# Reordering matmuls, mirror transposes, copies and a selection step in a nearest-neighbour message-passing kernel

## Chip, cores and metric

The kernel runs on one core of one Trainium2 chip. The metric is the device time of one execution in microseconds (us), given as the median of the runs shown. The profile is of one execution of its own; its times are counted from the start of its span.

## Reference

For each of two batches, the reference takes a context `xyz` of 512 dimensions by 512 points and finds, for each point, the 8 points at the smallest squared distance (itself among them). Four residual blocks then mix the 256 features of each point with those of its 8 neighbours:

```
sq  = sum(xyz * xyz, axis=1)
d2  = sq[:, :, None] + sq[:, None, :] - 2.0 * einsum('bdn,bdm->bnm', xyz, xyz)
_, idx = top_k(-d2, 8)
for i in range(4):
    p = leaky_relu(points, 0.01)
    g = gather(p, idx)                                # 8 neighbours of each point
    c = einsum('oi,bin->bon', w_center[i], p)
    gn = einsum('oi,bikn->bokn', w_neighbor[i], g)
    points = (c + gn.sum(axis=2)) / 9.0 + points
```

In this call the same array stands for both weights: it has two layers, block 0 uses the first, and blocks 1 to 3 the second (an index beyond the end is clamped). So one product with the weights serves the point and its neighbours, and the sum over neighbours and the point itself is a product with a 512x512 matrix of zeros and counts, called `mix` here.

## Kernel before, in words

Every fp32 operand of a large product is split in two fp32r parts, a head (a rounded copy, made by ScalarE, ACT in the profile) and a tail (the difference, made by VectorE, DVE, or in part by GpSimd, POOL). A product is then a sum of two or three fp32r matmuls on TensorE (PE).

Selection, per batch b: the Gram matrix of 512x512 is accumulated in four PSUM banks, one per row tile r of 128 points, over four chunks c of 128 dimensions. Only the upper blocks are computed (row tile r has 512 - 128r columns; `gram_tiles`, line 387, three matmuls for each c and r). When a row tile is complete, ACT copies its blocks right of the diagonal to SBUF (`upper`, line 198), and PE transposes them into the lower blocks of the later row tiles (`mirror(b, r)`, line 402: r transposes into row tile r; it first waits until the upper copies of row tiles 0 to r, at most three of them, are made). `column_norms` (line 408) spreads the squared norms over all partitions, `half_norms` (line 209) copies them. For each row tile, `choose(b, r)` on DVE subtracts the norms (line 311; for two row tiles of batch 1 ACT copies the row, line 205, and POOL subtracts, line 158), finds the top 8 (line 316) and replaces them by a large negative number (line 321). `mix_tile(b, r)` transposes that on PE with bf16 matmuls (lines 418 and 421), and `mix_copy(b, r)` on ACT (line 213) turns it into a quarter of `mix`. The two PSUM banks of a batch's mixing tiles alternate, so `mix_tile(b, r)` for r of 2 or 3 waits for the copy of tile r - 2.

A block, per batch: `t_product` (line 427) multiplies the activations by the weights: `t_start` takes the head products of the first two row tiles, `t_rest` the rest; `t_heads` (ACT, line 234) and `t_tails` (DVE, line 330) split the result; `mixed` (line 454) multiplies it by `mix` (for each of two feature tiles four tail matmuls, then four head matmuls); `update` (DVE, lines 337, 301 and 343) adds it to the features, applies the leaky ReLU, and subtracts the head, which ACT makes (`act_heads`, line 241). `first_act_heads` and `first_act` (ACT, lines 229 and 224) and `first_tails` (POOL, line 170) do the same for the input of block 0.

The order of each engine's work is written out by hand, one instruction list for each engine, with waits on semaphores between engines. An engine that waits holds up all that follows on its list. PE's list (lines 463 to 528) runs the Gram chunks of batch 0, then those of batch 1 with the mirrors and mixing tiles of batch 0 between them, then block 0 with the mixing tiles of batch 1 between its products, then blocks 1 to 3.

Of the kernel before, what the change touches and what calls it, by code (L numbers as in the profile page):

```python
# [11 lines left out]
def knn_message_passing(nc, x_dram, ctx_dram, wt_dram, out_dram):  # L12
    P = 128
    B, D, N = x_dram.shape
# [5 lines left out]
    CT, NT, DT = C // P, N // P, D // P  # L20
# [20 lines left out]
    with ctx:  # L41
        def sb(name, shape, dt=FP32):
            return ctx.enter_context(nc.sbuf_tensor(name, shape, dt))
# [13 lines left out]
        mix = sb("mix", [P, B, NT, N], FP32R)  # L57
# [7 lines left out]
        t_head = sb("t_head", [P, B, NT, D], FP32R)  # L65
        t_tail = sb("t_tail", [P, B, NT, D], FP32R)
# [13 lines left out]
        u_ps = [bank[4:6], bank[6:8]]  # L80
# [35 lines left out]
        u_done = [sem(f"u_done{b}") for b in range(B)]  # L116
# [68 lines left out]
        @block.scalar  # L185
        def _(se):
            def xyz_heads(b, tiles):
                for c in tiles:
                    se.wait_ge(xyz_loaded[b][c], 16)
                    se.activation(xyz_head[:, b, c, :], xyz[:, b, c, :], ACT.Copy).then_inc(xyz_head_ready[b], 1)  # L190

            def square(b, c):
                se.activation(squares[:, b, c, :], xyz[:, b, c, :], ACT.Square).then_inc(squares_ready[b], 1)  # L193

            def upper(b, r):

                se.wait_ge(gram_done[b], r + 1)
                se.activation(gram2[:, b, r, (r + 1) * P:N], gram[b][r][:, (r + 1) * P:N],  # L198
                              ACT.Copy).then_inc(upper_copied[b], 1)

            def rows(b):

                for r in POOL_ROWS[b]:
                    se.wait_ge(mirror_done[b], r)
                    se.activation(rank[:, b, r, :], gram[b][r][:, :], ACT.Copy).then_inc(row_copied[b], 1)

            def half_norms(b):
                se.wait_ge(norms_done[b], 1)
                se.activation(norms[:, b, :], norms_ps[b][:, :], ACT.Copy, scale=0.5).then_inc(norms_copied[b], 1)  # L209

            def mix_copy(b, r):
                se.wait_ge(mixt_done, b * NT + r + 1)
                se.activation(mix[:, b, :, r * P:(r + 1) * P],  # L213
                              mixt_ps[b][r % 2][:, :].rearrange("p (m n) -> p m n", m=NT),
                              ACT.Relu, bias=margin[:, :], scale=TAKEN_SCALE).then_inc(mix_copied, 1)

            def wt_heads():
                se.wait_ge(wt_loaded, 16)
                for k in range(NW):
                    se.activation(wt_head[:, k, :, :], wt[:, k, :, :], ACT.Copy).then_inc(wt_head_ready, 1)  # L220

            def first_act(b):
                for t in range(DT):
                    se.activation(act[:, b, t, :], feat[:, b, t, :], ACT.Prelu, alpha=SLOPE).then_inc(act_ready[b], 1)  # L224

            def first_act_heads(b):
                se.wait_ge(x_loaded[b], 16)
                for t in range(DT):
                    se.activation(act_head[:, b, t, :], feat[:, b, t, :], ACT.Prelu, alpha=SLOPE).then_inc(act_head_ready[b], 1)  # L229

            def t_heads(b, k):
                for h in range(H):
                    se.wait_ge(t_done[b], made(k, H, h + 1))
                    se.activation(t_head[:, b, h:NT:H, :], t_ps[b][h][:, :].rearrange("p (j o) -> p j o", j=TPB),  # L234
                                  ACT.Copy).then_inc(t_head_ready[b], 1)

            def act_heads(b, k):

                for t in range(DT):
                    se.wait_ge(feat_ready[b], made(k, DT, t + 1))  # L240
                    se.activation(act_head[:, b, t, :], feat[:, b, t, :], ACT.Prelu, alpha=SLOPE).then_inc(act_head_ready[b], 1)  # L241

            xyz_heads(0, [0, 1])
            square(0, 0)
            xyz_heads(0, [2])
            square(0, 1)
            xyz_heads(0, [3])
            square(0, 2)
            square(0, 3)
            xyz_heads(1, range(CT))  # L250
            half_norms(0)
            upper(0, 0)
            square(1, 0)
            upper(0, 1)
            square(1, 1)
            upper(0, 2)
            square(1, 2)
            square(1, 3)
            wt_heads()
            first_act_heads(0)  # L260
            se.wait_ge(consts_ready, 5)
            mix_copy(0, 0)
            first_act(0)
            first_act_heads(1)
            mix_copy(0, 1)
            first_act(1)
            half_norms(1)
            upper(1, 0)
            upper(1, 1)
            upper(1, 2)  # L270
            mix_copy(0, 2)
            rows(1)
            mix_copy(0, 3)
            t_heads(0, FIRST)
            t_heads(1, FIRST)
            for r in range(NT):
                mix_copy(1, r)
            act_heads(0, FIRST)
            act_heads(1, FIRST)
            for k in range(1, LAST):  # L280
                t_heads(0, k)
                t_heads(1, k)
                act_heads(0, k)
                act_heads(1, k)
            t_heads(0, LAST)
            t_heads(1, LAST)

        @block.vector
        def _(ve):
# [33 lines left out]
            def choose(b, r):  # L323
                find_top(b, r)
                take_out(b, r)

            def t_tails(b, k):
                for h in range(H):
                    ve.wait_ge(t_head_ready[b], made(k, H, h + 1))
                    ve.tensor_tensor(t_tail[:, b, h:NT:H, :], t_ps[b][h][:, :].rearrange("p (j o) -> p j o", j=TPB),  # L330
                                     t_head[:, b, h:NT:H, :].bitcast(FP32), ALU.subtract).then_inc(t_tail_ready[b], 1)
# [33 lines left out]
            choose(1, 1)  # L365
            t_tails(0, FIRST)
            choose(1, 2)
            t_tails(1, FIRST)
            choose(1, 3)
            update(0, FIRST, 1)  # L370
            update(1, FIRST, 1)
            for k in range(1, LAST):
# [11 lines left out]
        def _(pe):  # L384
# [7 lines left out]
            def gram_tiles(b, c, tiles=range(NT)):  # L392
                pe.wait_ge(xyz_tail_ready[b], c + 1)
                for r in tiles:
                    for i in range(3):
                        gram_part(b, c, r, i)

            def mirror(b, r):

                pe.wait_ge(upper_copied[b], min(r + 1, NT - 1))  # L400
                for q in range(r):
                    tr = pe.transpose(gram[b][r][:, q * P:(q + 1) * P], gram2[:, b, q, r * P:(r + 1) * P],  # L402
                                      ident[:, :])
                tr.then_inc(mirror_done[b], 1)
# [30 lines left out]
            def t_start(b, k, layer):  # L435
                pe.wait_ge(act_head_ready[b], made(k, DT, DT))
                for m in range(H):
                    products(b, layer, m, OF_HEADS, True, False)
# [8 lines left out]
            def t_product(b, k, layer):  # L447
                t_start(b, k, layer)
                t_rest(b, k, layer)

            def mixed(b, t, cols, ps):
                for part in (t_tail, t_head):
                    for m in range(NT):
                        mm = pe.matmul(ps[:, cols], part[:, b, m, t * P:(t + 1) * P], mix[:, b, m, cols],  # L454
                                       start=(part is t_tail and m == 0), stop=(part is t_head and m == NT - 1))
                mm.then_inc(u_done[b], 1)

            def u_product(b, k):
                pe.wait_ge(t_tail_ready[b], made(k, H, H))
# [14 lines left out]
            gram_tiles(0, 2)  # L474
            pe.wait_ge(consts_ready, 5)
            column_norms(0)
            gram_tiles(0, 3, [0, 1, 2])
            mirror(0, 1)
            gram_tiles(0, 3, [3])
            gram_tiles(1, 0, [0])  # L480
            mirror(0, 2)
            gram_tiles(1, 0, [1])
            mirror(0, 3)
            gram_tiles(1, 0, [2])
            pe.wait_ge(norms_copied[0], 1)
            gram_tiles(1, 0, [3])
            gram_tiles(1, 1)
# [2 lines left out]
            mix_tile(0, 1)  # L490
            pe.wait_ge(ve_rank_ready[0], 3)
            column_norms(1)
            gram_tiles(1, 3, [0, 1, 2])
            mirror(1, 1)
            gram_tiles(1, 3, [3])
            mirror(1, 2)
            mix_tile(0, 2)
            mirror(1, 3)
            pe.wait_ge(wt_tail_ready, 1)
            pe.wait_ge(ve_rank_ready[0], NT)  # L500
            pe.wait_ge(norms_copied[1], 1)
            t_start(0, FIRST, 0)
            mix_tile(0, 3)
            t_rest(0, FIRST, 0)
            pe.wait_ge(mix_copied, NT)
# [4 lines left out]
            pe.wait_ge(t_tail_ready[0], H)  # L510
            mixed(0, 0, slice(0, N), u_ps[0][0])
            mix_tile(1, 2)
            mixed(0, 1, slice(0, N), u_ps[0][1])
            mix_tile(1, 3)
            pe.wait_ge(mix_copied, 2 * NT)
            u_product(1, FIRST)
            pe.wait_ge(wt_tail_ready, NW)
# [30 lines left out]
```

## Time and profile before

| what | value |
|---|---|
| device time, median of 3 runs | 85.94 us |
| the runs | 86.57, 85.94, 85.11 us |
| device time of the profiled execution | 85.73 us |
| its span | 83.8 us |
| granted TensorE clock | 1.0 |

The span is what the profile shows of that execution; 1.93 us of its device time lie outside it. PEld is TensorE's weight load, which overlaps PE's matmuls. In a timeline row the first number is the start of the first instruction, the second the time until the end of the last; a bracket gives the idle time of the engine before it and what ended that. Matmuls overlap, so two of them that run one after the other start closer together than either one lasts.

### The profile page before, as it was taken

How to read it: one execution, taken by the hardware profiler on the slowest of the kernel's cores; microseconds unless marked ns; L12 is line 12 of the kernel's file. 1: busy time of each engine (PE TensorE's matmuls, PEld its weight loads, DVE VectorE, ACT ScalarE, POOL GpSimd, SP SyncE). 2: the span in 40 equal slices, each digit the busy share in tenths (PEclk: the TensorE clock that was granted, in tenths of full speed). 3: DMA queues.
4: the chain of work that ended last, by engine and by line, in shares of the span. 5: the costliest groups of instructions: out<-in, count | busy, mean ns of one | idle time of the engine just before them, and what ended most of it. 6: DMA issues, size and time to landing. Idle time of an engine off the chain costs nothing.

```text
span 83.8 us, 1247 instructions
## 1 busy us (share of the span) xinstructions
PE 78.1 (93%) x487; PEld 67.9 (81%) x487; DVE 60.1 (72%) x99; ACT 40.8 (49%) x73; POOL 15.6 (19%) x23
## 2 busy tenths in 40 slices
PE   4999997999959999979999999999999999999980
PEld 1399976999749999747899988899988899988880
DVE  1057898999239799926999479999279999463450
ACT  6359959939976629523337403338223337240000
POOL 6100002995992970000000000000000000000000
PEclk9999999999999999999999999999999999999999
DMA  1999980000000000000000000000000000001433
GB/s 34 316 336 368 387 300 10 0 8 0 0 0 0 0 0 4 0 8 0 0 4 0 0 0 0 0 8 0 0 0 0 0 0 0 0 0 57 180 147 125
DMA packets 2950, 4.80 MB, mean 57 GB/s; under 512 B 256, under 2 KB 1024, under 8 KB 2944
## 3 DMA queue, kind: packets, MB, share of 16 engines
q1 hardware_dynamic: 2944, 4.72, 16.0%
q8 instruction: 4, 0.07, 0.3%
q14 instruction: 2, 0.02, 0.1%
HBM read 3.67 MB, written 1.05 MB: 56 GB/s over the span
## 4 chain that ended last, share of the span: by engine, by line
PE 87%; ACT 9%; DVE 1%; issue 1%; ACTq 0%
PE bank L454 36%; PE bank L427 28%; PE bank L387 14%; PE bank L465 4%; ACT act L224 2%; ACT mix L213 2%; PE bank L402 2%; PE bank L418 2%; ACT gram L198 2%; ACT act_head L229 1%; PE bank L408 1%; ACT squares L193 1%; ACT norms L209 1%; PE bank L421 0%; DVE feat L349 0%
## 5 line engine op out<-in xcount | busy, mean ns | idle before, releaser
L454 PE MATMUL bank<-mix,t_tail 128*128 128x512 f32 (+2 forms) x68 | 17.9, 385 | 0.8 <-ACT mix L213 0.8
L454 PE MATMUL bank<-mix,t_head 128*128 128x512 f32 (+2 forms) x68 | 17.5, 380 | 0.0
L427 PE MATMUL bank<-wt_tail,act_head 128*128 128x256 f32 x64 | 16.5, 285 | 0.0
L427 PE MATMUL bank<-wt_head,act_head 128*128 128x256 f32 x64 | 16.4, 283 | 0.0
L241 ACT ACTIVATE act_head<-feat 128x512 fp32r<-128x512 f32 x12 | 7.6, 632 | 16.8 <-DVE feat L337 16.8
L454 PEld LDWEIGHTS bank<-mix,t_tail 128*128 128x128 f32 x68 | 12.1, 188 | 3.0 <-ACT mix L213 1.0
L454 PEld LDWEIGHTS bank<-mix,t_head 128*128 128x128 f32 x68 | 12.5, 188 | 2.4
L330 DVE TENSOR_TENSOR t_tail<-bank,t_head 128x512 fp32r<-128x512 f32 x16 | 11.0, 690 | 4.8 <-ACT t_head L234 4.6
L234 ACT ACTIVATE t_head<-bank 128x512 fp32r<-128x512 f32 x16 | 9.4, 596 | 7.7 <-PE bank L427 6.8
L427 PEld LDWEIGHTS bank<-wt_tail,act_head 128*128 128x128 f32 x64 | 12.2, 191 | 0.2
L427 PEld LDWEIGHTS bank<-wt_head,act_head 128*128 128x128 f32 x64 | 12.2, 191 | 0.1
L427 PE MATMUL bank<-wt_head,act_tail 128*128 128x256 f32 x64 | 11.7, 284 | 0.0
L387 PE MATMUL bank<-xyz_head 128*128 128x512 f32 (+3 forms) x32 | 11.5, 378 | 0.0
L387 PE MATMUL bank<-xyz_tail,xyz_head 128*128 128x512 f32 (+3 forms) x32 | 10.4, 326 | 0.0
L343 DVE TENSOR_TENSOR act_tail<-act,act_head 128x512 fp32r<-128x512 f32 x12 | 8.3, 692 | 2.7 <-ACT act_head L241 2.2
L387 PE MATMUL bank<-xyz_head,xyz_tail 128*128 128x512 f32 (+3 forms) x32 | 10.2, 322 | 0.0
L427 PEld LDWEIGHTS bank<-wt_head,act_tail 128*128 128x128 f32 x64 | 9.4, 192 | 0.0
L337 DVE SCALAR_TENSOR_TENSOR feat<-bank,feat 128x512 f32<-128x512 f32 x12 | 8.2, 685 | 1.0 <-PE bank L454 1.0
L301 DVE SCALAR_TENSOR_TENSOR act<-feat 128x512 f32<-128x512 f32 x12 | 8.3, 693 | 0.4
L293 DVE TENSOR_TENSOR xyz_tail<-xyz,xyz_head 128x512 fp32r<-128x512 f32 x8 | 5.2, 687 | 4.3 <-ACT xyz_head L190 4.3
L213 ACT ACTIVATE mix<-bank,margin 128x512 fp32r<-128x512 f32 x8 | 5.4, 686 | 5.2 <-PE bank L418 3.7
L387 PEld LDWEIGHTS bank<-xyz_head 128*128 128x128 f32 x32 | 6.6, 209 | 1.4 <-ACT xyz_head L190 0.6
(44 smaller groups left out, 89.1 us busy)
## 6 DMA issues: line engine op xcount, KB each, us to landing
xyz<-ctx_dram SPq DMA_DIRECT2D x8, 256.0 KB, 4.7
feat<-x_dram SPq DMA_DIRECT2D x2, 512.0 KB, 7.7
out_dram<-feat SPq DMA_DIRECT2D x3, 256.0 KB, 2.0
wt<-wt_dram SPq DMA_DIRECT2D x1, 512.0 KB, 6.5
out_dram<-feat SPq DMA_DIRECT2D x1, 192.0 KB, 1.9
out_dram<-feat SPq DMA_DIRECT2D x1, 64.0 KB, 1.6
```

Of the source, the lines that this page charges most:

```text
L213: se.activation(mix[:, b, :, r * P:(r + 1) * P], mixt_ps[b][r % 2][:, :].rearrange("p (m n) -> p m n", m=NT), ACT.Relu, bias=margin[:, :], ...
L234: se.activation(t_head[:, b, h:NT:H, :], t_ps[b][h][:, :].rearrange("p (j o) -> p j o", j=TPB), ACT.Copy).then_inc(t_head_ready[b], 1)
L241: se.activation(act_head[:, b, t, :], feat[:, b, t, :], ACT.Prelu, alpha=SLOPE).then_inc(act_head_ready[b], 1)
L293: ve.tensor_tensor(xyz_tail[:, b, c, :], xyz[:, b, c, :], xyz_head[:, b, c, :].bitcast(FP32), ALU.subtract).then_inc(xyz_tail_ready[b], 1)
L301: ve.scalar_tensor_tensor(act[:, b, t, :], feat[:, b, t, :], SLOPE, feat[:, b, t, :], ALU.mult, ALU.max).then_inc(act_ready[b], 1)
L330: ve.tensor_tensor(t_tail[:, b, h:NT:H, :], t_ps[b][h][:, :].rearrange("p (j o) -> p j o", j=TPB), t_head[:, b, h:NT:H, :].bitcast(FP32), ...
L337: ve.scalar_tensor_tensor(feat[:, b, t, :], u_ps[b][t][:, :], 1.0 / (KNN + 1.0), feat[:, b, t, :], ALU.mult, ALU.add).then_inc(feat_ready[ ...
L343: ve.tensor_tensor(act_tail[:, b, t, :], act[:, b, t, :], act_head[:, b, t, :].bitcast(FP32), ALU.subtract).then_inc(act_tail_ready[b], 1)
L387: mm = pe.matmul(gram[b][r][:, r * P:N], left_part[:, b, c, r * P:(r + 1) * P], right_part[:, b, c, r * P:N], start=(c == 0 and i == 0), s ...
L427: mm = pe.matmul(t_ps[b][m % H][:, j * D:(j + 1) * D], left_part[:, b, t, m * P:(m + 1) * P], right_part[:, layer, t, :], start=(start and ...
L454: mm = pe.matmul(ps[:, cols], part[:, b, m, t * P:(t + 1) * P], mix[:, b, m, cols], start=(part is t_tail and m == 0), stop=(part is t_hea ...
L465: pe.matmul(gram[1][3][:, :], zeros[:, 0:P], zeros[:, :], start=True, stop=True)
```

## The change

It alters the order of three instruction lists and adds or removes no instruction of an engine. On ACT, both `first_act(0)` and `first_act_heads(1)` go ahead of `mix_copy(0, 0)`, and `first_act(1)` goes ahead of `mix_copy(0, 1)`. On DVE, `choose(1, 3)` goes ahead of `t_tails(1, FIRST)`. On PE, the last Gram chunk of each batch is no longer split around a mirror: for batch 0, the first row tile of batch 1 goes between the last chunk and the mirrors; for batch 1, `mix_tile(0, 2)` and `t_start(0, FIRST, 0)` go there. And `mixed` is cut into its tails and heads, so that `mix_tile(1, 3)` can stand between them for batch 0's second feature tile.

```
 (ACT)
             first_act_heads(0)
+            first_act(0)
+            first_act_heads(1)
             se.wait_ge(consts_ready, 5)
             mix_copy(0, 0)
-            first_act(0)
-            first_act_heads(1)
+            first_act(1)
             mix_copy(0, 1)
-            first_act(1)
             half_norms(1)
...
 (DVE)
             choose(1, 2)
+            choose(1, 3)
             t_tails(1, FIRST)
-            choose(1, 3)
             update(0, FIRST, 1)
...
 (PE)
+            def mixed_tails(b, t, cols, ps):
+                for m in range(NT):
+                    pe.matmul(ps[:, cols], t_tail[:, b, m, t * P:(t + 1) * P], mix[:, b, m, cols],
+                              start=(m == 0), stop=False)
+
+            def mixed_heads(b, t, cols, ps):
+                for m in range(NT):
+                    mm = pe.matmul(ps[:, cols], t_head[:, b, m, t * P:(t + 1) * P], mix[:, b, m, cols],
+                                   start=False, stop=(m == NT - 1))
+                mm.then_inc(u_done[b], 1)
+
             def mixed(b, t, cols, ps):
...
+                mixed_tails(b, t, cols, ps)
+                mixed_heads(b, t, cols, ps)
...
             column_norms(0)
-            gram_tiles(0, 3, [0, 1, 2])
+            gram_tiles(0, 3)
+            gram_tiles(1, 0, [0])
             mirror(0, 1)
-            gram_tiles(0, 3, [3])
-            gram_tiles(1, 0, [0])
+            gram_tiles(1, 0, [1])
             mirror(0, 2)
-            gram_tiles(1, 0, [1])
+            gram_tiles(1, 0, [2])
             mirror(0, 3)
-            gram_tiles(1, 0, [2])
             pe.wait_ge(norms_copied[0], 1)
             gram_tiles(1, 0, [3])
...
             column_norms(1)
-            gram_tiles(1, 3, [0, 1, 2])
-            mirror(1, 1)
-            gram_tiles(1, 3, [3])
-            mirror(1, 2)
+            gram_tiles(1, 3)
             mix_tile(0, 2)
-            mirror(1, 3)
             pe.wait_ge(wt_tail_ready, 1)
             pe.wait_ge(ve_rank_ready[0], NT)
             pe.wait_ge(norms_copied[1], 1)
             t_start(0, FIRST, 0)
+            mirror(1, 1)
+            mirror(1, 2)
+            mirror(1, 3)
             mix_tile(0, 3)
             t_rest(0, FIRST, 0)
...
             mixed(0, 0, slice(0, N), u_ps[0][0])
             mix_tile(1, 2)
-            mixed(0, 1, slice(0, N), u_ps[0][1])
+            mixed_tails(0, 1, slice(0, N), u_ps[0][1])
             mix_tile(1, 3)
+            mixed_heads(0, 1, slice(0, N), u_ps[0][1])
             pe.wait_ge(mix_copied, 2 * NT)
             u_product(1, FIRST)
```

## Rows read from the trace of the kernel before

**Rows 1.** The page's busy time by engine, and the granted clock in 40 slices.

```profile
PE 78.1 (93%) x487; PEld 67.9 (81%) x487; DVE 60.1 (72%) x99; ACT 40.8 (49%) x73; POOL 15.6 (19%) x23
...
PEclk9999999999999999999999999999999999999999
```

**Rows 2.** The page's chain that ended last, shares of the span by engine.

```profile
PE 87%; ACT 9%; DVE 1%; issue 1%; ACTq 0%
```

**Rows 3.** Timeline of PE around the mirrors, and the start of batch 1's first product.

```profile
12.77 0.28 PE L387 MATMUL bank<-xyz_tail,xyz_head 128*128 128x256 f32 x1
12.89 0.29 PE L387 MATMUL bank<-xyz_head,xyz_tail 128*128 128x256 f32 x1
13.66 0.33 PE L402 MATMUL bank<-ident,gram 128*128 128x128 f32 x1 [0.48 <-ACT gram L198]
13.74 0.30 PE L387 MATMUL bank<-xyz_head 128*128 128x128 f32 x1
...
14.11 0.45 PE L387 MATMUL bank<-xyz_head 128*128 128x512 f32 x1
...
14.85 0.38 PE L402 MATMUL bank<-ident,gram 128*128 128x128 f32 x2
...
23.37 0.28 PE L387 MATMUL bank<-xyz_head,xyz_tail 128*128 128x256 f32 x1
24.61 0.33 PE L402 MATMUL bank<-ident,gram 128*128 128x128 f32 x1 [0.96 <-ACT gram L198]
...
29.13 0.28 PE L427 MATMUL bank<-wt_tail,act_head 128*128 128x256 f32 x1
```

**Rows 4.** Timeline of PE, last mixing tiles and the start of batch 1's mixing.

```profile
34.73 1.18 PE L454 MATMUL bank<-mix,t_tail 128*128 128x512 f32 x4
35.75 1.08 PE L454 MATMUL bank<-mix,t_head 128*128 128x512 f32 x4
36.67 0.40 PE L418 MATMUL bank<-ident_bf,left 128*128 128x128 bf16 x4
36.90 0.22 PE L421 MATMUL bank<-ident_bf,taken_bf 128*128 128x128 bf16 x1
37.90 1.20 PE L454 MATMUL bank<-mix,t_tail 128*128 128x512 f32 x4 [0.78 <-ACT mix L213]
```

**Rows 5.** Timeline of ACT: upper copies, activations, mixing copies, block 1's last activation.

```profile
14.01 0.28 ACT L198 ACTIVATE gram<-bank 128x128 f32<-128x128 f32 x1
...
16.26 1.15 ACT L229 ACTIVATE act_head<-feat 128x512 fp32r<-128x512 f32 x2
19.04 0.69 ACT L213 ACTIVATE mix<-bank,margin 128x512 fp32r<-128x512 f32 x1 [1.64 <-PE bank L418]
...
23.79 0.93 ACT L198 ACTIVATE gram<-bank 128x384 f32<-128x384 f32 x3
...
27.37 0.69 ACT L213 ACTIVATE mix<-bank,margin 128x512 fp32r<-128x512 f32 x1
...
43.92 0.64 ACT L241 ACTIVATE act_head<-feat 128x512 fp32r<-128x512 f32 x1 [1.43 <-DVE feat L337]
```

**Rows 6.** Timeline of DVE: batch 1's selection and the first tails of block 0.

```profile
24.39 0.69 DVE L311 TENSOR_TENSOR rank<-bank,norms 128x512 f32<-128x512 f32 x1 [2.91 <-ACT gram L198]
...
26.51 0.68 DVE L311 TENSOR_TENSOR rank<-bank,norms 128x512 f32<-128x512 f32 x1
...
29.24 1.41 DVE L330 TENSOR_TENSOR t_tail<-bank,t_head 128x512 fp32r<-128x512 f32 x2 [0.52 <-ACT t_head L234]
```

**Rows 7.** Timeline of POOL: its part of batch 1's selection.

```profile
27.10 2.55 POOL L158 TENSOR_TENSOR rank<-rank,norms 128x512 f32<-128x512 f32 x2 [1.62 <-ACT rank L205]
```

**Rows 8.** Timeline of PE at block 1's product for batch 1.

```profile
44.31 0.40 PE L427 MATMUL bank<-wt_head,act_tail 128*128 128x256 f32 x2
44.61 0.39 PE L427 MATMUL bank<-wt_tail,act_head 128*128 128x256 f32 x1
```

**Rows 9.** Busy time in a stretch: its bounds, length, then PE, PEld, DVE, ACT, POOL, clock, DMA.

```profile
42.00:56.00 14.00, 14.00 (x89) 12.63 (x88) 11.96 (x19) 5.19 (x9) 0.00 (x0) 1.00 0.01 2
```

More of the change, by code:

```diff
@@ L449, in t_product @@
                 t_rest(b, k, layer)
-            def mixed(b, t, cols, ps):
[L452 to L456, printed above, removed]
+            def mixed_tails(b, t, cols, ps):
[7 more added lines that the diff above has]
+                mm.then_inc(u_done[b], 1)
+            def mixed(b, t, cols, ps):
+                mixed_tails(b, t, cols, ps)
+                mixed_heads(b, t, cols, ps)
             def u_product(b, k):
```

## Prediction

> **What bounds the kernel now.** I read the page first. PE is busy for 93% of the span, at a granted clock that no slice shows below full, the higher of its two levels, 2.4 GHz [rows 1]; and the chain that ended last runs on PE for 87% of the span [rows 2]. So PE is the bound, and what is to be found is the time in which it stands still. Next I read PE's timeline for brackets. After the first loads it shows three, all before block 1: before the first mirror of batch 0, 0.48 us, released by ACT's upper copy; before the first mirror of batch 1, 0.96 us, released by the same kind of copy [rows 3]; and before batch 1's first mixing, 0.78 us, released by ACT's mixing copy of line 213 [rows 4]. From block 1 on PE is busy without a gap; the stretch from 42 to 56 us shows it, 14.00 of 14.00 us [rows 9]. Last come the timelines of ACT, DVE and POOL, to see what is late once PE no longer waits [rows 5 to 7].
>
> The brackets understate the gaps. A matmul of 256 columns starts 0.12 us after the one before it (12.77 to 12.89) though it lasts 0.28 [rows 3]. So the place where the next could have started is 12.89 + 0.12 = 13.01, and the gap to 13.66 is **0.65** us. Likewise 23.37 + 0.12 = 23.49, and to 24.61 it is **1.12** us [rows 3]. I take these. The Trainium skill says the same of busy time (Perfetto Trace Analysis, Identifying the Most-Contended Engine): occupancy by matmuls is no measure of how close TensorE is to its limit, since they are pipelined. By the three brackets alone the sum would be 0.48 + 0.96 + 0.78 = 2.22 us, and the time 83.7 us; by starts it is the one worked out below.
>
> **Part by part.** No instruction of an engine comes or goes. No DMA moves either, and the list of SP stays as it is.
>
> First gap. PE has 0.37 us of the last row tile and 0.74 us of batch 1's first row tile ready (13.74 to 14.11 to 14.85) [rows 3]. The change puts both ahead of the first mirror, which then comes at 13.01 + 1.11 = 14.12; in the trace it could start at 13.66. Cover left 0.46 us, so the whole 0.65 goes; without that cover it would stay. The second mirror waits for the third upper copy, done at 14.01 + 0.28 = 14.29 [rows 5]; its slot is 14.12 plus one transpose (0.08, 13.66 to 13.74) plus the next row tile, which by column count is between the 0.37 and the 0.74, so 14.57 to 14.94. It passes. The first row tile of batch 1 writes a bank that no norm needs; the wait for the norms' copy stays ahead of the fourth row tile. DVE needs the first mirror only after its first `choose`, so it neither gains nor loses.
>
> Second gap. In the trace's clock less 0.65, PE is free at 22.84. Now the last row tile (0.37), `mix_tile(0, 2)` (a mixing tile: 36.67 to 36.90 and one more slot of 0.06, 0.29 us [rows 4]) and `t_start` (eight matmuls at 0.12, 0.96) go ahead of the mirrors, which come at 22.84 + 1.62 = 24.46. The upper copies ended at 24.72 in the trace [rows 5]; that less 0.65 is 24.07, even if ACT gains nothing of its own. So the whole 1.12 goes. ACT does gain: it idled 1.64 us before the first mixing copy [rows 5], and the change puts four activations there, so its upper copies could start at 23.79 - 1.64 = 22.15. The first of them needs the first row tile, done about 22.1 by PE's new clock; the third needs the third row tile (last matmul 23.37 + 0.28 - 0.65 = 23.0), so all three are done near 23.3 and the cover is 1.2 us. What is queued behind the moved steps: `mix_tile(0, 2)` needs the copy of tile 0, which on ACT now comes after three pairs of activations of 1.15 each, 16.26 + 3 x 1.15 = 19.7 [rows 5], and ends near 20.4, over 2 us before use. `t_start` waits for the norms' copy on ACT, done by 22.2, against 23.5. POOL gets its activations sooner, so `t_rest` is not delayed. And the mirrors, now behind `t_start`, still end earlier than before, which serves ACT's row copies and POOL.
>
> Between the second and third gap PE must not meet a new wait. Up to `t_product(1)`, which began at 29.13 [rows 3], PE is now 1.77 us early: 27.36. It waits there for the mixing copy of tile 3, which ended at 28.06 [rows 5]. That copy stands behind two row copies on ACT, which stand behind the mirrors. Mirrors from 24.46, six transposes at 0.08 and 0.25 more until the last has ended (it lasts 0.33): 25.2. Two row copies, at most the 1.15 of two activations: 26.35. Mixing copy, 0.69: 27.0. Cover 0.3 us, the thinnest so far. DVE idled until 24.39 for batch 1's first upper copy [rows 6]; with that copy done at 22.6 it starts at 22.7, and at 2.12 us for a `choose` (24.39 to 26.51) two are done by 27.0. Then the tails of `t_product(0)`, which waited for ACT (29.24, so PE sets them), move with PE to 27.5 and end at 28.9.
>
> DVE's moved `choose(1, 3)`: two further selections, at most 2.12 each, and 1.44 without the subtraction of 0.68 [rows 6], end between 31.7 and 33.1. `choose(1, 3)` waits for POOL's second subtraction, at 29.65 in the trace [rows 7] and some 1.3 us earlier now. Queued behind it are `t_tails(1)`, 1.41 us [rows 6], done at 33.1 to 34.5, and needed by PE only at batch 1's mixing, 35.2 in the new clock (below). The cover is 0.7 to 2.1 us; I take the upper one, since POOL's rows come with the subtraction already made.
>
> Third gap. Before, from 34.73: tails 1.02 us, heads 0.92, mixing tile 0.29, then standing until 37.90 [rows 4]. The first four matmuls after a mixing tile cost 0.10 more than the four that follow them without one (1.02 against 0.92). Now: tails 1.02, mixing tile 0.29, heads 1.02, and batch 1's mixing can start 2.33 us after 34.73, against 3.17. That saves 0.84, and 0.10 more as it now follows matmuls of its own kind: **0.94** us. It must still wait for the copy: the last matmul of the mixing tile was at 36.90 and the mixing started at 37.90, so the copy takes 1.00 us. The new slot is 0.06 + 1.02 = 1.08 us after that matmul. Cover 0.08 us, as good as none, so I bound this term by 0.6 (the copy found 0.3 late) and 0.94. What is late next: ACT makes the head of batch 0's next activation only after that copy, and DVE's four updates hang on it up to the last act head at 43.92, which released PE at 44.61, 0.06 later than it could have gone (44.31 + 2 x 0.12 = 44.55) [rows 5, 8]. From the last mixing matmul to there are 44.61 - 36.90 = 7.71 us, which the change leaves alone. PE in the new order needs 1.08 + (44.55 - 37.90 - 0.10) = 7.63. So this chain decides by 0.08 us, and what counts is how much sooner the last mixing matmul comes: it was 2.17 us after 34.73 and is now 1.02 + 0.23 = 1.25 after it, **0.92**.
>
> Sum: 0.65 + 1.12 + 0.92 = 2.69 us. From there on PE is the bound without a gap, and everything follows as before. The span goes from 83.8 to 81.1 us, the profiled execution from 85.73 to 83.0, and the median of 85.94 (0.21 above that execution) to **83.2** us.
>
> **The rivals.**
> (a) The third gap stays at about its size: the last mixing copy comes later, as ACT or DVE is behind. For it, a cover of 0.08 us; against it, that the copy's own chain has 2 us to spare on DVE. It gives 0.65 + 1.12 = 1.77 us, with up to 0.3 of the third: 83.9 to 84.2 us.
> (b) The gain of the second gap is given back at `t_product(1)`, as the mixing copy of tile 3 now sits behind row copies that themselves wait for the mirrors (cover 0.3 us). If these come 1 us later than I place them, PE stands 0.7 us there: 83.9 us.
> (c) The change doesn't do what it says: PE still stands at the mirrors, since the upper copies shift by as much as the mirrors. For that ACT would have to end them after 24.46; by its rows it needs 24.07 at worst. Only the third term is left: 85.0 us.
> (d) Slower: `choose(1, 3)` ahead of `t_tails(1)` puts POOL on the path of batch 1's mixing. POOL's list is served in order, row copies from ACT first (it idled 1.62 us for them [rows 7]). From its second subtraction follow a selection of 1.4 us and tails of 1.41 us, so it decides once it ends after 35.2 - 2.9 = 32.3 us, 2.65 us later than even before the change, and the kernel is slower than before from 35.0 us on. At 36.5 us the time would be 87.4 us. Nothing in the trace delays POOL by that much.
>
> **How the numbers follow.** The forecast, all three gaps gone: 0.72. (a) and (b) together 0.18, (c) 0.06, (d) 0.04. The low end takes all 2.71 us and a run 0.8 us under the median, as the lowest of the three was: 85.11 - 2.71 = 82.4. The high end takes in (a) and (b), up to 84.2, with 0.4 us for the spread of the runs: 84.6. 2% of 85.94 is 1.72 us, about what a measurement of this kernel can tell from no change, so the bound is 84.22. The forecast and most of (a) and (b) lie below it: faster 0.82; the rest of them and (c): 0.14; (d): 0.04.
>
> **What would show it.** In the changed kernel's PE timeline no bracket stands ahead of the mirrors of either batch. The upper copies of batch 1 start on ACT near 22.2 us and DVE's subtraction near 22.7. `t_product(1)` starts at 27.4, batch 1's mixing near 35.3 with a bracket under 0.2 us, block 1's second product near 41.9. PE's busy time stays at 78 us. A bracket at `t_product(1)` speaks for (b), one before batch 1's mixing for (a), one at the mirrors for (c), and a DVE bracket that names POOL before `choose(1, 3)` for (d). The prediction is wrong if the time saved by block 1's second product is given back later, where no gap stands now.

## Result and profile after

The changed kernel takes 83.0 us (median of 4 runs, 82.55 to 83.56) against 86.06 us (median of 4, 85.11 to 86.57): a ratio of 0.9698, with a 95% interval of 0.9645 to 0.975. The ratio and its interval are estimated over the fast runs, so they need not agree with the quotient of the two medians, which is 0.964. The forecast was 83.2 us, from 82.4 to 84.6. The profiled execution took 82.55 us, the lowest of the four; its span is 80.8 us, at a granted clock of 1.0.

The page of the kernel after, busy time by engine and shares of the chain that ended last; ACT has left the chain [rows 1, 2]:

```profile
PE 77.3 (96%) x487; PEld 67.4 (83%) x487; DVE 60.1 (74%) x99; ACT 41.2 (51%) x73; POOL 15.5 (19%) x23
...
PE 96%; DVE 1%; issue 0%
```

PE's timeline of the kernel after, at the places of [rows 3], [rows 4] and [rows 8]: the norms of batch 0 from which I count below, batch 0's first mirror, the norms of batch 1, batch 1's mirrors, `t_product(1)`, the last mixing tile with batch 1's mixing, and block 1's second product.

```profile
10.20 1.07 PE L408 MATMUL bank<-squares,ones 128*128 128x512 f32 x2
...
13.49 0.40 PE L387 MATMUL bank<-xyz_head,xyz_tail 128*128 128x512 f32 x1
13.73 0.27 PE L402 MATMUL bank<-ident,gram 128*128 128x128 f32 x1
...
19.98 1.08 PE L408 MATMUL bank<-squares,ones 128*128 128x512 f32 x2
...
23.01 0.22 PE L418 MATMUL bank<-ident_bf,left 128*128 128x128 bf16 x1
23.04 0.36 PE L427 MATMUL bank<-wt_tail,act_head 128*128 128x256 f32 x1
...
24.07 0.82 PE L402 MATMUL bank<-ident,gram 128*128 128x128 f32 x6
...
26.97 0.28 PE L427 MATMUL bank<-wt_tail,act_head 128*128 128x256 f32 x1
...
33.82 0.22 PE L421 MATMUL bank<-ident_bf,taken_bf 128*128 128x128 bf16 x1
33.85 1.17 PE L458 MATMUL bank<-mix,t_head 128*128 128x512 f32 x4
34.87 1.16 PE L453 MATMUL bank<-mix,t_tail 128*128 128x512 f32 x4
35.86 1.07 PE L458 MATMUL bank<-mix,t_head 128*128 128x512 f32 x4
...
41.22 0.40 PE L427 MATMUL bank<-wt_head,act_tail 128*128 128x256 f32 x2
41.53 0.39 PE L427 MATMUL bank<-wt_tail,act_head 128*128 128x256 f32 x1
41.75 0.28 PE L427 MATMUL bank<-wt_head,act_head 128*128 128x256 f32 x1
```

No row behind the norms of batch 0 has a bracket, these or others: all three are gone. Two short waits stand in their place. One is that of PE's weight load for the mixing copy, below (engine, line, releaser: total us, times, longest); the other is ahead of block 1's second product, which starts 0.07 us later than two steps of 0.12 after the row before it (41.22 + 0.24 = 41.46, against 41.53).

```profile
PEld bank L453 <- ACT mix L213: 0.2, 1, 0.2
```

ACT's and DVE's timelines of the same kernel, at the places of [rows 5] and [rows 6]:

```profile
19.06 0.68 ACT L213 ACTIVATE mix<-bank,margin 128x512 fp32r<-128x512 f32 x1
...
21.79 1.18 ACT L198 ACTIVATE gram<-bank 128x384 f32<-128x384 f32 x3
...
25.57 0.69 ACT L213 ACTIVATE mix<-bank,margin 128x512 fp32r<-128x512 f32 x1
...
34.08 0.69 ACT L213 ACTIVATE mix<-bank,margin 128x512 fp32r<-128x512 f32 x1 [0.59 <-PE bank L421]
```

```profile
22.38 0.69 DVE L311 TENSOR_TENSOR rank<-bank,norms 128x512 f32<-128x512 f32 x1 [1.22 <-ACT gram L198]
...
31.19 1.28 DVE L330 TENSOR_TENSOR t_tail<-bank,t_head 128x512 fp32r<-128x512 f32 x2
...
78.49 0.29 DVE L349 SCALAR_TENSOR_TENSOR feat<-bank,feat 128x128 f32<-128x128 f32 x1 [0.28 <-PE bank L458]
```

ACT no longer idles before its first mixing copy (1.64 us before), and DVE waits 1.22 us for batch 1's first upper copy instead of 2.91.

**A measure without the input loads.** PE started the norms of batch 0 at 10.20 us here, and at 10.52 in the profile before; that part is not in the change. So I count from that matmul to the start of the last DVE instruction. In the kernel before, these two rows and the norms of batch 1, which part the first two stretches of the table, are:

```profile
10.52 1.07 PE L408 MATMUL bank<-squares,ones 128*128 128x512 f32 x2
...
20.98 1.08 PE L408 MATMUL bank<-squares,ones 128*128 128x512 f32 x2
...
81.57 0.29 DVE L349 SCALAR_TENSOR_TENSOR feat<-bank,feat 128x128 f32<-128x128 f32 x1 [0.28 <-PE bank L454]
```

Before it is 81.57 - 10.52 = 71.05 us, after it 78.49 - 10.20 = 68.29: **2.76 us** less, where the medians differ by 3.06. A second profile of the changed kernel gave 68.30. By stretches:

| stretch on PE, start to start | before | after | saved | forecast |
|---|---|---|---|---|
| norms of batch 0 to norms of batch 1 (first gap) | 10.46 | 9.78 | 0.68 | 0.65 |
| to `t_product(1)` (second gap) | 8.15 | 6.99 | 1.16 | 1.12 |
| to batch 1's mixing (third gap) | 8.77 | 7.90 | 0.87 | 0.84 |
| to block 1's second product | 6.71 | 6.66 | 0.05 | 0.08 |
| to the last DVE instruction | 36.96 | 36.96 | 0.00 | 0 |

### The profile page after: what moved, and what is told of

The parts are those of the page before. It is cut to its first block, busy times and chain, and to the rows that moved or that the text cites. A ratio compares the mean times of both kernels' runs of the same rounds, so it can differ in the third digit from the quotient of the medians.

```text
span 80.8 us, 1247 instructions
## 1 busy us (share of the span) xinstructions
PE 77.3 (96%) x487; PEld 67.4 (83%) x487; DVE 60.1 (74%) x99; ACT 41.2 (51%) x73; POOL 15.5 (19%) x23
## 4 chain that ended last, share of the span: by engine, by line
PE 96%; DVE 1%; issue 0%
PE bank L427 29%; PE bank L387 19%; PE bank L453 19%; PE bank L458 18%; PE bank L473 4%; PE bank L418 2%; PE bank L408 2%; PE bank L402 2%; PE bank L421 1%; DVE feat L349 0%; DVE zeros L352 0%
## 5 line engine op out<-in xcount | busy, mean ns | idle before, releaser
L387 PE MATMUL bank<-xyz_head 128*128 128x512 f32 (+3 forms) x32 | 11.0, 358 | 0.0
L387 PEld LDWEIGHTS bank<-xyz_head 128*128 128x128 f32 x32 | 6.1, 194 | 1.7 <-ACT xyz_head L190 0.8
L387 PEld LDWEIGHTS bank<-xyz_tail,xyz_head 128*128 128x128 f32 x32 | 6.1, 189 | 0.8 <-issue 0.5
```

The lines of the kernel that those rows point to most:

```text
L387: mm = pe.matmul(gram[b][r][:, r * P:N], left_part[:, b, c, r * P:(r + 1) * P], right_part[:, b, c, r * P:N], start=(c == 0 and i == 0), s ...
```

## Experiments

Each kernel is given by what it keeps of the change or alters in it. "Counted" is the measure above, from one profile each, with the two starts between which it counts; it was the same within 0.01 us in the two profiles of the changed kernel.

| kernel | median us | kernel before us | ratio (95% interval) | counted us (from, to) | less than before |
|---|---|---|---|---|---|
| gap1_alone | 84.85 | 85.65 | 0.9904 (0.9872 to 0.9935) | 70.37 (10.01, 80.38) | 0.68 |
| gap2_pe_alone | 84.59 | 85.65 | 0.9877 (0.983 to 0.9923) | 70.01 (10.44, 80.45) | 1.04 |
| gap3_alone | 84.86 | 85.65 | 0.9906 (0.9869 to 0.9943) | 70.13 (10.59, 80.72) | 0.92 |
| pe_list_only | 83.21 | 85.65 | 0.972 (0.9655 to 0.9785) | 68.39 (10.47, 78.86) | 2.66 |
| act_dve_only | 84.65 | 86.02 | 0.9866 (0.9809 to 0.9923) | 70.21 (10.16, 80.37) | 0.84 |
| mirrors_early_act_new | 83.54 | 86.02 | 0.9698 (0.9648 to 0.9749) | 68.27 (10.57, 78.84) | 2.78 |
| mirrors_early_act_old | 83.96 | 86.02 | 0.9757 (0.9709 to 0.9804) | 68.92 (10.85, 79.77) | 2.13 |
| last_tile_first_dve_old | 82.26 (one run) | 86.02 | none | 68.20 (9.99, 78.19) | 2.85 |
| after_again | 82.94 | 85.93 | 0.9668 (0.9619 to 0.9718) | 68.30 (10.64, 78.94) | 2.75 |
| last_tile_first | 82.61 | 85.93 | 0.961 (0.9561 to 0.966) | 67.95 (11.17, 79.12) | 3.10 |

**One gap at a time.** Three kernels, each with one of PE's three moves and the lists of ACT and DVE as before.

gap1_alone:

```
-            gram_tiles(0, 3, [0, 1, 2])
-            mirror(0, 1)
-            gram_tiles(0, 3, [3])
+            gram_tiles(0, 3)
             gram_tiles(1, 0, [0])
-            mirror(0, 2)
+            mirror(0, 1)
             gram_tiles(1, 0, [1])
-            mirror(0, 3)
+            mirror(0, 2)
             gram_tiles(1, 0, [2])
+            mirror(0, 3)
```

> Only the first of PE's three moves is made: the last Gram chunk of batch 0 whole and batch 1's first row tile ahead of the first mirror. If each gap is a thing of its own and PE is the bound behind it, the bracket before the first mirror of batch 0 is gone, all that follows on PE starts 0.65 us sooner, the brackets of 0.96 and 0.78 us stay, and the median falls by 0.65 us. If the time of one gap only moves into the next (the rival), the second bracket grows to about 1.6 us and the time stays.

The brackets of PE in gap1_alone, from 9.5 to 40 us:

```profile
23.42 0.33 PE L402 MATMUL bank<-ident,gram 128*128 128x128 f32 x1 [0.95 <-ACT gram L198]
36.71 1.20 PE L453 MATMUL bank<-mix,t_tail 128*128 128x512 f32 x4 [0.78 <-ACT mix L213]
```

The first bracket is gone, the others keep their size, and 0.68 us is saved. The time didn't move into the next gap.

gap2_pe_alone:

```
-            gram_tiles(1, 3, [0, 1, 2])
-            mirror(1, 1)
-            gram_tiles(1, 3, [3])
-            mirror(1, 2)
+            gram_tiles(1, 3)
             mix_tile(0, 2)
-            mirror(1, 3)
...
             t_start(0, FIRST, 0)
+            mirror(1, 1)
+            mirror(1, 2)
+            mirror(1, 3)
             mix_tile(0, 3)
```

> Only the second of PE's moves: mixing tile 2 and the start of block 0's first product ahead of batch 1's mirrors; the lists of ACT and DVE as before. If the moved matmuls (1.62 us) cover the upper copies though ACT comes to them as late as before, the bracket at these mirrors is gone and the median falls by 1.12 us. If the earlier upper copies on ACT are what takes the gap away (the rival), a bracket of 0.5 us or more stays at the mirrors and the median falls by less than 0.6 us.

PE's waits in gap2_pe_alone, but for one at the start, no longer hold the 0.96 us at batch 1's mirrors (the 0.5 at L402 is batch 0's first mirror), though ACT idles as long as before ahead of its first mixing copy:

```profile
PE bank L453 <- ACT mix L213: 0.8, 1, 0.8
PE bank L402 <- ACT gram L198: 0.5, 1, 0.5
```

```profile
18.97 0.69 ACT L213 ACTIVATE mix<-bank,margin 128x512 fp32r<-128x512 f32 x1 [1.64 <-PE bank L418]
...
23.25 0.58 ACT L209 ACTIVATE norms<-bank 128x512 f32<-128x512 f32 x1
```

PE's order alone covers the copies. It saved 1.04 us, not 1.12; where the rest stays shows in pe_list_only, below.

gap3_alone:

```
-            mixed(0, 1, slice(0, N), u_ps[0][1])
+            mixed_tails(0, 1, slice(0, N), u_ps[0][1])
             mix_tile(1, 3)
+            mixed_heads(0, 1, slice(0, N), u_ps[0][1])
```

> Only the third of PE's moves: the last mixing tile between the tails and the heads of batch 0's second feature tile; DVE's list as before. If DVE has that selection done in time without its own move (it ended at 34.91 us, the new slot is 35.75), the bracket before batch 1's mixing falls below 0.2 us and the median by 0.92 us. If the selection has to be moved as well (the rival), a bracket stands before the mixing tile instead and the median falls by less than 0.5 us.

Only the weight load still shows the wait for the mixing copy, at 0.2 us instead of 1.0, and 0.92 us is saved, as expected. DVE's old order was early enough.

**All of PE's list, and nothing else.** pe_list_only has the three edits above together.

> All three moves of PE's list, none of ACT's or DVE's. If PE's order alone covers every wait, the median falls by 2.69 us as in the whole change, with the last selection of batch 1 done some 0.4 us ahead of its mixing tile. If ACT's and DVE's orders carry part of the gain (the rival), it falls by 2.2 us or less and a bracket on PE shows where.

PE's order alone brings 2.66 us of 2.76, and the ratios (0.972 against 0.9698) can't be told apart. The missing 0.1 us is at one place, the start of `t_start`. In PE's timeline of pe_list_only its first matmul starts 0.14 us after the mixing tile's last one (after: 23.01 to 23.04, 0.03), with the norms' copy, for which it waits, ending on ACT at 22.58 + 0.59 = 23.17:

```profile
23.28 0.22 PE L418 MATMUL bank<-ident_bf,left 128*128 128x128 bf16 x1
23.42 0.35 PE L427 MATMUL bank<-wt_tail,act_head 128*128 128x256 f32 x1
```

```profile
22.58 0.59 ACT L209 ACTIVATE norms<-bank 128x512 f32<-128x512 f32 x1
```

The same step is 24.09 - 23.95 = 0.14 us in gap2_pe_alone, where the copy ends at 23.25 + 0.58 = 23.83. So what ACT's move adds to PE's is most likely an earlier norms' copy, not the earlier upper copies, for which PE doesn't wait here. That is told by exclusion: the next latest of the conditions of `t_start`, DVE's subtraction for batch 0's last row tile, was met at 19.24 + 0.68 = 19.92. No wait view names the copy, and why PE starts only 0.25 us behind its end was not tried.

**ACT's and DVE's lists, and nothing else.** act_dve_only:

```
+            first_act(0)
+            first_act_heads(1)
             se.wait_ge(consts_ready, 5)
             mix_copy(0, 0)
-            first_act(0)
-            first_act_heads(1)
+            first_act(1)
             mix_copy(0, 1)
-            first_act(1)
...
+            choose(1, 3)
             t_tails(1, FIRST)
-            choose(1, 3)
```

> The new lists of ACT and DVE, PE's list as before. If ACT's earlier copies are a second cover of the same gap, the bracket at batch 1's mirrors shrinks by the time that ACT idled, from 0.96 to some 0.1 us, the two other brackets stay (0.48 and 0.78 us), and the median falls by 0.9 us, though the same gap is gone by PE's order alone too. If ACT's order is worth only what it adds to PE's order (0.1 us), the rival, the bracket stays above 0.7 us and the median falls by less than 0.3 us.

0.84 us is saved without touching PE's list. The bracket of 0.96 us is gone; from the last matmul before the mirror to the mirror it is 0.40 us, of which 0.12 is the usual step:

```profile
23.02 0.28 PE L387 MATMUL bank<-xyz_head,xyz_tail 128*128 128x256 f32 x1
23.42 0.33 PE L402 MATMUL bank<-ident,gram 128*128 128x128 f32 x1
```

So 0.28 us of the 1.12 stays, somewhat more than expected. ACT's move takes away most of the gap that PE's move takes away by itself, and the two don't add up: 0.84 and 1.04 us alone, 1.16 together.

**Two covers of one gap.** In the next two kernels the mirrors of batch 1 stand ahead of `t_start`, so that only the last row tile and a mixing tile are ahead of them. The first keeps ACT's new order, the second has the old one (`mix_copy(0, 0)` ahead of `first_act(0)`).

```
             gram_tiles(1, 3)
             mix_tile(0, 2)
+            mirror(1, 1)
+            mirror(1, 2)
+            mirror(1, 3)
...
             t_start(0, FIRST, 0)
-            mirror(1, 1)
-            mirror(1, 2)
-            mirror(1, 3)
             mix_tile(0, 3)
```

> The whole change, but with batch 1's mirrors ahead of the start of block 0's first product instead of behind it; ACT's new order kept. The mirrors come about 1 us sooner on PE, the upper copies just before them. If ACT's order is cover enough, no bracket above 0.15 us stands there and the median is that of the whole change within 0.2 us. If the first product's start is needed as cover (the rival), a bracket of 0.5 us or more stands there.

> As the run before it, but with ACT's old order, so that neither cover is there. If the two are covers of one and the same gap, it comes back now: upper copies end about 1 us later than the mirrors could start, brackets of 0.6 to 0.7 us in sum at the mirrors, and the median is 0.5 to 0.7 us above that of the whole change. If ACT's order doesn't matter (the rival), the time is that of the run before it.

With ACT's new order the mirrors follow without a wait (first fence) and the counted time is that of the changed kernel, 0.02 us lower. With the old one PE waits for the upper copies (second fence), and 0.65 us of the gap is back. So behind the last row tile and a mixing tile one more cover is enough: `t_start` ahead of the mirrors, with ACT's old order (pe_list_only), or ACT's new order. Without both, more than half of the gap returns; and ACT's new order without any move of PE leaves 0.28 us (act_dve_only). By the medians alone, 83.54 and 83.96, the two can't be told apart with certainty.

```profile
23.39 0.22 PE L418 MATMUL bank<-ident_bf,left 128*128 128x128 bf16 x1
23.45 0.82 PE L402 MATMUL bank<-ident,gram 128*128 128x128 f32 x6
```

```profile
24.27 0.93 PE L402 MATMUL bank<-ident,gram 128*128 128x128 f32 x6 [0.37 <-ACT gram L198]
```

**The last tile earlier still.** `mix_tile(1, 3)` goes right behind `mix_tile(1, 2)`, and `mixed(0, 1)` runs in one piece again. The first of the two kernels has `choose(1, 3)` behind `t_tails(1, FIRST)`, as before the change; the second keeps DVE's new order.

```
             mix_tile(1, 2)
-            mixed_tails(0, 1, slice(0, N), u_ps[0][1])
             mix_tile(1, 3)
-            mixed_heads(0, 1, slice(0, N), u_ps[0][1])
+            mixed(0, 1, slice(0, N), u_ps[0][1])
```

> The whole change, but with the last mixing tile of batch 1 right behind the third, ahead of the tails of batch 0's second feature tile, and DVE's old order (last selection behind the tails of batch 1's product). If DVE's move is what lets PE take this tile so early, PE stands here 0.2 to 0.4 us before the tile for DVE's selection. If DVE has slack without its move (the rival), no bracket stands there.

> The changed kernel itself, beside the next run on the same chip: 2.6 to 2.8 us below the kernel before.

> The whole change, but with the last mixing tile of batch 1 right behind the third, ahead of the tails of batch 0's second feature tile, with DVE's new order. If the chain of mixing copy, ACT's activation heads and DVE's updates is what decides by less than 0.1 us in the changed kernel, this copy comes 1 us sooner, no wait is left before batch 1's mixing or block 1's second product, and one change of operand kind on PE less is paid: 0.10 + 0.07 + 0.07 = 0.24 us below the changed kernel. If PE is the bound by itself there (the rival), it is at most 0.1 us below. If DVE's selection is not done in time, a bracket stands before the tile and the time is no better.

With DVE's old order PE's weight load waits for the selection; so here, and in no other kernel of the table, DVE's move is worth something, 68.20 - 67.95 = 0.25 us (one profile of each):

```profile
PEld bank L418 <- DVE left L321: 0.2, 1, 0.2
```

With the new order no wait is left, and 0.35 us is saved over the changed kernel beside it (67.95 against 68.30), more than the 0.24 expected; the medians are 0.33 us apart. Block 1's second product follows at the usual distance:

```profile
42.01 0.40 PE L427 MATMUL bank<-wt_head,act_tail 128*128 128x256 f32 x2
42.25 0.28 PE L427 MATMUL bank<-wt_tail,act_head 128*128 128x256 f32 x1
42.37 0.28 PE L427 MATMUL bank<-wt_head,act_head 128*128 128x256 f32 x1
```

Up to block 1's second product the gain is what was expected: by the stretches of the table above 7.90 becomes 7.81 us and 6.66 becomes 6.51, 0.24 together. The 0.11 that I had not counted lies mostly behind that product's start, where the last stretch takes 36.87 us instead of 36.96. In the changed kernel its first matmul of `wt_tail` and `act_head` (the second row) waits: it starts 0.31 us after the row before it, 0.07 more than here, and the next one 0.22 us after it, where it is 0.12 here. So the wait costs some 0.1 us behind itself. The Trainium skill has a rule that fits (TensorE: Matmul & The Clock Gate, Step-by-step: what each phase is for): TensorE takes weight loads ahead of the matmuls in flight. The trace agrees: here the weight load of this matmul starts at 42.13, 0.12 us ahead of it, and in the changed kernel at 41.53, together with it. That the late weight load is what costs the 0.10 us no run here shows.

## Why the prediction was right

- The bound. That PE is the bound, so that a gap taken away is time taken away, holds: the savings of the three PE moves alone (0.68 + 1.04 + 0.92 = 2.64) make those of all three together (2.66), and from block 1's second product on nothing changed (36.96 us both times).
- Gaps by starts, not by brackets. The three brackets add up to 2.22 us, the starts to 2.69, and 2.76 was saved. The Trainium skill warns that matmul busy time is no good measure of how close TensorE is to its limit, since matmuls are pipelined (Perfetto Trace Analysis, Identifying the Most-Contended Engine). The trace agrees: in the changed kernel PE counts as busy for all of the 31.33 us from the norms of batch 0 to block 1's second product, and last_tile_first still does that stretch in 31.08.
- First gap: 0.65 forecast, 0.68 measured, in the change and in gap1_alone. Where the 0.03 us more comes from, and the 0.04 in the second gap, was not tried.
- Second gap: 1.12 forecast, 1.16 in the change. The step "even if ACT gains nothing of its own" held for the upper copies and missed 0.1 us at the start of `t_start`, most likely for the norms' copy: the prediction has it done by 22.2, 1.3 us ahead of need, by ACT's new order; with the old one it ends only 0.25 us ahead of that matmul.
- `t_product(1)`: the mixing copy of tile 3 ended at 25.57 + 0.69 = 26.26, PE came at 26.97. The cover that I put at 0.3 us and called the thinnest so far was 0.7; rival (b) did not occur.
- DVE: I took the upper cover of 2.1 us for the tails of batch 1; they ended at 31.19 + 1.28 = 32.47, 2.4 us before they were needed. But the change doesn't need DVE's move at all, which I had priced as a risk only: pe_list_only does without.
- Third gap and the chain behind it. From the last mixing matmul to block 1's second product it was to remain 7.71 us; it is 41.53 - 33.82 = 7.71. PE by itself would have gone 0.07 us sooner (0.08 forecast). So the whole term, 0.92, came out as forecast, but it is parted otherwise, 0.87 and 0.05 instead of 0.84 and 0.08: I had put a mixing tile at 0.29 us where it takes 0.26 (33.59 + 0.23 + 0.03 = 33.85), and as the chain behind it stayed as long, the 0.03 us were lost again. That this chain decides by so little is shown by last_tile_first, where it is 1 us early and the wait is gone.
- Rival (c), that PE still stands at the mirrors, and rival (d), that POOL comes onto the path, did not occur; POOL's second subtraction, which was to decide from 32.3 us on, ended at 27.89. mirrors_early_act_old shows what (c) would have cost in part, 0.65 us.
- PE's busy time was to stay at 78 us and is 77.3. Of the 0.8 us, 0.3 lie ahead of the norms of batch 0, where nothing was changed; 0.5 went with the brackets, as the last matmul ahead of each counts as busy to its end, some 0.16 us past the usual step.
- The span was to be 81.1 us and is 80.8. The change accounts for 2.76 us of the 3.0 us less; the rest, 0.3 us, is the earlier start of the norms of batch 0, which I did not forecast: luck.

## What to carry over

Count the gap of a pipelined engine from start to start against the usual step, and put independent matmuls ahead of those that read a copy until they take as long as the copy does. Ask for each move whether another covers the same gap: two covers don't add up, and a part that seems to do nothing may be what a further step needs (DVE's move, for the last tile). A wait that holds PE for only 0.07 us cost another 0.1 us behind it here.

## What the hardware showed that I had not expected

The difference between the two profiles of the changed kernel, 0.4 us in the span, comes from the first 11 us. They start the norms of batch 0 at 10.20 and 10.64 us; the ten experiments' lie between 9.99 and 11.17, with the same instructions ahead of them. From there on the two of the changed kernel agree to 0.01 us. These are the norms in after_again and last_tile_first; in the first of them PE waited for DVE's sums of squares:

```profile
10.64 1.10 PE L408 MATMUL bank<-squares,ones 128*128 128x512 f32 x2 [0.34 <-DVE squares L297]
```

```profile
11.17 1.07 PE L408 MATMUL bank<-squares,ones 128*128 128x512 f32 x2
```

A stretch counted between two instructions of the trace thus told 0.1 us apart, where medians of 4 to 12 runs leave intervals of 0.5 to 1.1 us. That it repeats so well was seen on two profiles of one kernel only. What it is in the loading of the inputs that varies was not tried.
